# A new order of work ahead of the first FFN tile, and FFN passes over 704 columns, in a decoder layer

**Trace summary.** The page is one execution under the profiler, slowest core; times in us unless marked ns, Lnnn a source line. Parts: engine busy times, 40 slices in busy tenths (PEclk is TensorE's granted clock), DMA queues, the critical chain, the costliest instruction groups (busy, mean ns, idle before and its releaser), DMA issues.

```text
span 122.4 us, 1742 instructions
## 1 busy us (share of the span) xinstructions
PE 90.3 (74%) x509; PEld 66.6 (54%) x509; DVE 101.6 (83%) x205; ACT 83.4 (68%) x195; POOL 62.3 (51%) x97
## 2 busy tenths in 40 slices
PE   3857999979999949919999993252847566186980
PEld 3736666649969728719877682130424343144950
DVE  0468899999979999089574997989999999999962
ACT  3046878394899459957964699890595997747730
POOL 7067890019469988811905546068006977432300
PEclk9999999999999999995899999955586799955599
DMA  2999940000000046230000000000000011111012
GB/s 81 266 384 308 296 145 0 5 0 0 3 3 0 5 104 239 58 101 17 0 0 0 5 0 0 0 0 0 0 0 3 17 37 34 43 48 43 0 43 86
DMA packets 8403, 7.26 MB, mean 59 GB/s; under 512 B 1565, under 2 KB 7786, under 8 KB 8394
## 3 DMA queue, kind: packets, MB, share of 16 engines
q1 hardware_dynamic: 7466, 6.79, 18.3%
q0 software_dynamic: 192, 0.36, 0.9%
q10 hardware_dynamic: 736, 0.00, 0.3%
HBM read 5.74 MB, written 1.42 MB: 58 GB/s over the span
## 4 chain that ended last, share of the span: by engine, by line
PE 14%; ACT 13%; DVE 13%; issue 11%; POOL 4%; DVEq 0%; ACTq 0%; POOLq 0%
PE bank L585 3%; PE bank L475 3%; PE bank L463 2%; PE bank L593 2%; ACT area L861 2%; DVE area L1052 2%; ACT t_big L755 2%; ACT area L752 2%; PE bank L534 2%; DVE t_sb L1175 2%; ACT qtT L752 2%; POOL x_sb L383 2%; DVE x_sb L1151 2%; POOL area L401 1%; ACT squares L785 1%
## 5 line engine op out<-in xcount | busy, mean ns | idle before, releaser
L401 POOL TENSOR_TENSOR area<-area,wsb_gu 128x352 f32<-128x352 f32 x16 | 15.8, 1011 | 10.9 <-ACT area L861 7.6
L534 PE MATMUL bank<-qguT,qxT 128*128 128x352 bf16 x64 | 15.1, 375 | 2.0 <-DVE x_sb L1132 1.8
L585 PE MATMUL bank<-qwdT,qtT 128*128 128x256 bf16 x48 | 8.8, 334 | 9.4 <-ACT qtT L752 9.4
L463 PE MATMUL bank<-ident,area 128*128 128x128 f32 x80 | 11.3, 304 | 2.9 <-DVE area L1052 2.8
L463 PEld LDWEIGHTS bank<-ident,area 128*128 128x128 f32 x80 | 10.6, 214 | 3.6 <-DVE area L1052 3.3
L363 POOL TENSOR_SCALAR wgu_sb<-wgu_sb,w_inv 128x256 f32<-128x256 f32 x11 | 7.3, 679 | 8.7 <-ACT w_big L755 8.7
L585 PEld LDWEIGHTS bank<-qwdT,qtT 128*128 128x128 bf16 x48 | 4.8, 115 | 12.1 <-ACT qtT L752 11.1
L861 ACT ACTIVATE area<-area,z_scale 128x352 f32<-128x352 f32 x16 | 8.4, 580 | 4.2 <-DVE area L1163 2.8
L534 PEld LDWEIGHTS bank<-qguT,qxT 128*128 128x128 bf16 x64 | 6.9, 116 | 7.3 <-DVE x_sb L1132 2.2
L450 PE MATMUL bank<-wqkvT,z1T 128*128 128x384 f32 (+1 forms) x32 | 10.5, 483 | 0.0
L755 ACT ACTIVATE t_big<-t_sb,t_inv 128x704 bf16<-128x704 f32 x8 | 7.0, 879 | 4.4 <-DVE t_inv L1192 4.4
(11 more groups left out here) (134 smaller groups left out, 251.9 us busy)
## 6 DMA issues: line engine op xcount, KB each, us to landing
out_dram<-x_sb SPq DMA_DIRECT2D x8, 128.0 KB, 1.7
wd_sb<-in_L_ffn_w_down_dram SPq DMA_DIRECT2D x2, 352.0 KB, 5.5
wsb_gu<-scale_rows SPq DMA_DIRECT2D x2, 352.0 KB, 3.8
wgu_sb<-in_L_ffn_w_gate_dram SPq DMA_DIRECT2D x1, 640.0 KB, 7.9
wgu_sb<-in_L_ffn_w_up_dram SPq DMA_DIRECT2D x1, 640.0 KB, 6.0
x_sb<-in_x_dram SPq DMA_DIRECT2D x2, 256.0 KB, 3.8
x_sb<-in_x_dram SPq DMA_DIRECT2D x1, 512.0 KB, 6.7
ctx_sb<-in_ctx_dram SPq DMA_DIRECT2D x1, 512.0 KB, 8.2
```

The source lines that it names most:

```text
L401: gp.tensor_tensor(sg[:, n % 2, cols], sg[:, n % 2, cols], wsb_gu[:, 1, cols], ALU.mult).then_inc(sg_scaled, 1)
L463: last = pe.matmul(bank[banks[u]][:, (2 * c + j) * P:(2 * c + j + 1) * P], pv[:, h, first_pair[q] + k, c * P:(c + 1) * P], ident[:, :], st ...
L534: last = pe.matmul(bank[FFN_BANKS[k][a]][:, 0:FH], qxT[:, n, c, :], qguT[:, c, a, k * FH:(k + 1) * FH], start=(c == 0), stop=(c == KC - 1))
L585: last = pe.matmul(bank[b][:, 0:HID], qtT[:, n % 2, t, :], qwdT[:, t, :], start=(t == 0), stop=(t == FT - 1))
```

**Starting point.**

- time, median of 3 runs: 124.75 us (123.94 to 126.32)
- time of the profiled execution: 124.2 us
- its span: 122.4 us
- VectorE busy: 101.6 us (83%)
- TensorE busy: 90.3 us (74%)
- ScalarE busy: 83.4 us (68%)
- GpSimd busy: 62.3 us (51%)

**Computes.**

```python
x = x + attention(layernorm(x))                 # causal over the 4 positions, 16 heads of 16
x = x + cross_mix(layernorm(x), ctx)            # softmax((ctx Wq + bq)(ctx Wk + bk)^T), 256x256 per position
# FFN on z = layernorm(x), with weights of 704 rows
scale = max(|x|) / GLOBAL_DIV; xr = (x / scale)[:, idx]
scale_x = max(|xr|, axis=1) / 448.0; qx = fp8(xr / scale_x)        # also for t, and per row for W
g, u = qlinear(qx, w_gate), qlinear(qx, w_up)   # 256 -> 704
t = silu(g) * u
x = x + qlinear(quantise(t), w_down)            # 704 -> 256
```

**Change tried.** The eight PSUM banks become one tensor, the two gate banks lie side by side and so do the two up banks, and from tile 1 on `scale_gate`, `silu`, `scale_silu` and `activations` cover 704 columns in one instruction; the values over the scale and `sum_t` do so for all tiles but the last. The z values of both halves move from GpSimd (and ScalarE) to VectorE. GpSimd computes the inverse deviation of half 0 ahead of the indirect stores of the down weights. The order of calls changes on all four engines, and some banks with it.

```diff
-        FFN_BANKS = [(0, 1), (2, 3)]            # [pass][gate or up]
+        psum = es.enter_context(nc.psum_tensor("psum", [P, 8, 512], F32))
+        bank = [psum[:, i, :] for i in range(8)]
+        FFN_BANKS = [(0, 1), (2, 3)]            # [gate or up][pass]
+        def front_passes(n):
+            return ((0, FH), (FH, FF)) if n == 0 else ((0, FF),)
+        def back_passes(n):
+            return ((0, FF),) if n < NT - 1 else ((0, FH), (FH, FF))
+        LAST_DOWN_BANKS = {NT - 2: 3, NT - 1: 5}
-        QX_BANKS = [(0, 1), (4, 5)]
-        DOWN_T_BANKS, WEIGHT_BANKS = (0, 1), [(2, 3), (6, 7)]
+        QX_BANKS = [(2, 3), (4, 5)]
+        DOWN_T_BANKS, WEIGHT_BANKS = (0, 1), [(6, 7), (6, 7)]
+        X1T_BANKS = [(4, 5), (6, 7)]
 # GpSimd
+            inverse_deviation_2(0)
             file_down_rows()
-            inverse_deviation_2(0)
-            z_over_scale(0)
             inverse_deviation_3(0)
...
             scale_silu(0)
-            for n in range(NT + 1):
-                if n == 1:
-                    inverse_deviation_2(1)
-                if n + 1 < NT:
-                    scale_silu(n + 1)
-                if n == 1:
-                    z_over_scale(1)
-                if n == 2:
-                    inverse_deviation_3(1)
-                if 3 <= n:
-                    add_output(n - 3)
+            scale_silu(1)
+            inverse_deviation_2(1)
+            scale_silu(2)
+            scale_silu(3)
+            inverse_deviation_3(1)
+            for n in range(SEQ, NT):
+                scale_silu(n)
+                if n < NT - 1:
+                    add_output(n - SEQ)
+            gp.wait_ge(qt_ready, NT - 2)
+            add_output(NT - 5)
+            add_output(NT - 4)
+            gp.wait_ge(qt_ready, NT + 1)
+            add_output(NT - 3)
 # TensorE
             weights_T(0)
-            pe.wait_ge(x1_out, 2)
-            weights_T(1)
-            pe.wait_ge(qwT_out, 4)
             attention_T(1, (2, 3), 0)
             attention_T(1, (2, 3), 1)
             project(1, 0)
-            pe.wait_ge(x2_ready, 2)
+            pe.wait_ge(qwT_out, 4)
+            weights_T(1)
+            pe.wait_ge(attT_out, 4)
             rounded_T(0, 0, QX_BANKS[0][0])
             rounded_T(0, 1, QX_BANKS[0][1])
...
             gate(0)
             up(0)
+            gate(1)
             project(1, 1)
-            gate(1)
 # ScalarE
             cross_out(2)
+            squares_of_x1(0, 0)
+            pair_out(x1T, 0, 0, X1T_BANKS[0], x1T_ps, x1T_out)
             exp_scores(1)
             cross_out(3)
-            half_T(x1T, 0, (0, 1), x1T_ps, x1T_out)
-            squares_of_x1(0)
+            pair_out(x1T, 0, 1, X1T_BANKS[0], x1T_ps, x1T_out)
+            squares_of_x1(0, 1)
             act.activation(warm[:, :], ones[:, 0:1], ACT.Silu)
-            gate_up_weights(0)
             deviations(0)
             squares_of_deviations(0)
+            attention_out(1, 0, 2)
             z_over_scale(0)
-            attention_out(1, 0, 2)
+            attention_out(1, 1, 3)
+            gate_up_weights(0)
+            z_T(0, 0, QX_BANKS[0][0])
             gate_up_weights(1)
-            attention_out(1, 1, 3)
-            z_T(0, 0, QX_BANKS[0][0])
             z_T(0, 1, QX_BANKS[0][1])
             silu(0)
             silu(1)
 # VectorE
+            def z_values(h):
+                dve.wait_ge(z_inv_ready, h + 1)
+                for n in range(h * SEQ, (h + 1) * SEQ):
+                    v.tensor_scalar(z_val[:, n, :], dev_sb[:, n, :], z_inv[:, n:n + 1], None, ALU.mult
+                                    ).then_inc(z_val_ready, 1)
             def scale_gate(n):
-                for k in range(2):
+                for k, (lo, hi) in enumerate(front_passes(n)):
...
-                    v.tensor_tensor(g1[:, n % 2, cols], bank[FFN_BANKS[k][0]][:, 0:FH],
-                                    wsb_gu[:, 0, cols], ALU.mult).then_inc(g1_ready[k], 1)
+                    v.tensor_tensor(like_psum(g1[:, n % 2, :], lo, hi), ffn_psum(0, lo, hi),
+                                    like_psum(wsb_gu[:, 0, :], lo, hi), ALU.mult).then_inc(g1_ready, 1)
...
             probabilities(1)
-            up_difference()
+            weighted_values(1, (1, 2))
             add_cross(0, 0)
             add_cross(0, 1)
-            weighted_values(1, (1, 2))
+            weighted_values(1, (3,))
             z_scales(0)
-            weighted_values(1, (3,))
+            up_difference()
+            z_values(0)
             round_z(0)
             add_projection(1, 0)
...
             scale_gate(0)
-            add_projection(1, 1)
             scale_gate(1)
             for n in range(NT):
                 if 3 <= n and n + 2 < NT:
                     scale_gate(n + 2)
                 activations(n)
                 t_maximum(n)
+                if n == 0:
+                    add_projection(1, 1)
...
                 if n == 2:
+                    z_values(1)
                     round_z(1)
...
-                if n >= 2:
+                if 2 <= n < NT - 1:
                     scale_down(n - 2, bank[DOWN_BANK])
...
+            scale_down(NT - 3, bank[DOWN_BANK])
```

More of the change, by code:

```diff
@@ L161, in decoder_layer_kernel, with front_count, back_count, ffn_psum @@
         warm = sb("warm", [P, 1])
-        bank = [es.enter_context(nc.psum_tensor(f"bank{i}", [P, 512], F32)) for i in range(8)]
+        psum = es.enter_context(nc.psum_tensor("psum", [P, 8, 512], F32))
+        bank = [psum[:, i, :] for i in range(8)]
         FFN_BANKS = [(0, 1), (2, 3)]
+        def front_passes(n):
+            return ((0, FH), (FH, FF)) if n == 0 else ((0, FF),)
+        def front_count(n, k=0):
+            return k + 1 if n == 0 else n + 2
+        def back_passes(n):
+            return ((0, FF),) if n < NT - 1 else ((0, FH), (FH, FF))
+        def back_count(n, k=0):
+            return n + k + 1
+        def ffn_psum(a, lo, hi):
+            if hi - lo == FF:
+                return psum[:, FFN_BANKS[a][0]:FFN_BANKS[a][1] + 1, 0:FH]
+            return bank[FFN_BANKS[a][lo // FH]][:, 0:FH]
+        def like_psum(ap, lo, hi):
+            return ap[:, lo:hi].rearrange("p (k j) -> p k j", k=2) if hi - lo == FF else ap[:, lo:hi]
         QT_BANK, DOWN_BANK = 6, 7
+        LAST_DOWN_BANKS = {NT - 2: 3, NT - 1: 5}
         X1_BANKS = [(6, 7), (4, 5)]
         XM_BANKS = [(0, 1), (6, 7)]
-        QX_BANKS = [(0, 1), (4, 5)]
-        DOWN_T_BANKS, WEIGHT_BANKS = (0, 1), [(2, 3), (6, 7)]
+        QX_BANKS = [(2, 3), (4, 5)]
+        DOWN_T_BANKS, WEIGHT_BANKS = (0, 1), [(6, 7), (6, 7)]
+        X1T_BANKS = [(4, 5), (6, 7)]
         QKV_BANKS = [(0, 1, 2, 3), (2, 3, 4, 5)]
@@ L376, in file_down_rows @@
                     ).then_inc(qwdT_stored, 16)
[L378 to L384, removed]
             over_scale(0)
@@ L533, in gate_or_up @@
                 for c in range(KC):
-                    last = pe.matmul(bank[FFN_BANKS[k][a]][:, 0:FH], qxT[:, n, c, :],
+                    last = pe.matmul(bank[FFN_BANKS[a][k]][:, 0:FH], qxT[:, n, c, :],
                                      qguT[:, c, a, k * FH:(k + 1) * FH],
@@ L578, in down @@
                     pe.wait_ge(qwdT_in, 32)
-                b = DOWN_BANK if n < NT - 1 else 5
-                if 1 <= n < NT - 1:
+                b = LAST_DOWN_BANKS.get(n, DOWN_BANK)
+                if n == NT - 2:
+                    pe.wait_ge(t_ready, front_count(NT - 1))
+                elif 1 <= n < NT - 2:
                     pe.wait_ge(o1_ready, n)
@@ L700, in _ @@
             project(1, 0)
-            pe.wait_ge(x2_ready, 2)
+            pe.wait_ge(qwT_out, 4)
+            weights_T(1)
+            pe.wait_ge(attT_out, 4)
             rounded_T(0, 0, QX_BANKS[0][0])
             rounded_T(0, 1, QX_BANKS[0][1])
-            pe.wait_ge(attT_out, 4)
+            pe.wait_ge(x2_ready, 2)
             gate(0)
             up(0)
+            gate(1)
             project(1, 1)
-            gate(1)
             pe.wait_ge(qwT_out, 6)
-            for u in range(2):
-                residual_T(1, (6, 7), u)
+            residual_T(1, X1T_BANKS[1], 0)
             gate(2)
             up(1)
+            residual_T(1, X1T_BANKS[1], 1)
             mix(1, 0)
@@ L770, in deviations, with squares_of_x1 @@
                                    scale=-float(HID)).then_inc(dev_ready, 1)
[L772 to L776, removed]
+            def squares_of_x1(h, u):
+                act.wait_ge(x1_out, 2 * h + u + 1)
+                for n in range(h * SEQ + 2 * u, h * SEQ + 2 * u + 2):
                     act.activation(squares[:, n, :], x1_sb[:, n, :], ACT.Square, bias=row_sum[:, 0, n:n + 1],
@@ L797, in down_weights_out, with pair_out @@
                      ).then_inc(qwT_out, 1)
[L799 to L805, removed]
+            def pair_out(dst, h, u, banks, full, done):
+                act.wait_ge(full, 2 * h + u + 1)
+                n = h * SEQ + 2 * u
+                copy(dst[:, :, n * P:(n + 2) * P],
```

(86 more changed lines are left out.)

47 lines of the change are left out of this document (16 added, 31 removed).

**Predicted.** VectorE, almost gapless in the FFN tiles, was taken to set the end from about 40 us. Gains and costs summed as 2.5 - 0.8 + 1.5 - 1.2 + 0.6 + 0.8 = 3.4 us, giving 121.3 us, range 118.6 to 124.6.

**After the run.** Change in run time: -4.4%.

The changed kernel takes 118.85 us (median of 4 runs, 118.20 to 119.53) against 124.47 us before (4 runs): a ratio of 0.9563, 95% interval 0.9476 to 0.9650, so 5.6 us or 4.4% faster. The profiled execution took 119.25 us, with a span of 117.4 us. VectorE's busy time fell from 101.6 to 100.3 us only; its idle time inside the span fell from 20.8 to 17.1 us. What was won is mostly waiting.

A forecast was written before the change was run, and what follows sets the result against it.

The forecast's parts named there:

- the front: Ahead of the first FFN tile: refilled VectorE waits gain 2.5 of 6.7 us idle at the first scaled silu product.
- the wide passes: FFN tiles: 704-column operations replace 352-column pairs, about 0.07 us at each of three places and 8 tiles, some 1.5 us.
- the last tile: End of kernel: perhaps 0.8 us gained, as one scale_down leaves the queue ahead of the last activations.
- The second projection: Half 1's projection on VectorE, moved behind the first maximum: 0.8 us given back.
- The rival that was named: FFN tiles: whole-width silu, GpSimd product and activations wait for one another, 0.6 us a tile, 126.2 us; slower 0.10.
- The z values of half 1: VectorE's full FFN stretch: four z values cost 1.2 us; their removal from GpSimd may return some 0.6 us.

**Why the prediction was right, and where its terms were not.**

The forecast was 121.3 us (118.6 to 124.6), faster by over 2% with a chance of 0.62. The kernel takes 118.85 us against 124.47 us (ratio 0.9563, 0.9476 to 0.9650). Direction and place were right; the sum was 3.4 us, the gain 5.6 us. The time lies only 0.25 us inside the lower end of the range, and it got that near in part by luck: the front was put far too low, and terms that brought next to nothing (the wide passes, the last tile) made up for some of it.

**The main cause.** The new order of the queues ahead of the first FFN tile makes the kernel faster, not the wide passes. With all passes put back to 352 columns the changed kernel still takes 119.17 us (ratio 0.9581); with the wide passes alone the old kernel gets slower (ratio 1.0078, 1.0045 to 1.0112). Two parts of the order were priced by runs. The first is GpSimd's queue: before, it computed the inverse deviation, for which VectorE stood idle 3.48 us, behind six indirect stores. Taking it ahead of them alone gives 123.96 us (ratio 0.9933), and with the z values taken off GpSimd as well 122.54 us (ratio 0.9831). The second is VectorE's order around the first cross add: with it put back, the ratio is 0.9771, about 2.6 us of time lost against 0.9563. The parts don't add up, as each needs the others: with only the inverse deviation put behind the stores the kernel takes 124.45 us (ratio 0.9990), so all of the gain is gone. From 122.54 us to the 119.17 us with 352-column passes the whole rest of the order is at work; of its moves only VectorE's order around the cross add and the second projection were tried by themselves.

**The front: forecast 2.5 us, too small.** The prediction took from the waits ahead of the first tile a gain of 2.5 us at the first scaled silu product. The trace has GpSimd's first product at 65.74 us before and at 61.33 us after, 4.41 us earlier, of which 0.42 us was already won at the first projection add (41.54 and 41.12 us). This term was mis-sized. Its ground was that ScalarE copies the gate weights only behind both attention copies and the z magnitudes. That order is right, but the prediction did not ask when the attention copies come. What it missed is what the reorder gives TensorE: the weighted values now fill VectorE's wait, so TensorE gets the attention of half 1 early and runs its 40 transposes without a gap, in 5.10 us from 49.32 us on. With VectorE's old order around the cross add put back it waits 2.15 and 1.69 us among them, ScalarE waits 2.14 us for them with the gate weights' copy behind, and the first gate matmul starts at 61.69 instead of 59.02 us.

**Missed: 0.8 us ahead of 40 us.** From the maximum of the gate weights to the first projection add VectorE takes 28.87 us before and 28.12 us after. Two waits of it, 0.65 us for the exponentials of the context and 0.17 us for keys and values, are gone, as the reciprocals now stand behind the difference of the gate weights and ScalarE's order changed with them. The prediction's account began at 40 us. All four runs on the old order take 28.85 to 29.00 us here and all four on the new one 27.90 to 27.98, so it belongs to the order; no run isolated it.

**The second projection: forecast to cost 0.8 us behind the first maximum.** Put back ahead of tile 1's gate products, it makes VectorE wait 2.73 us and the stage from the first cross add to the activations of tile 0 is 1.82 us longer, but the stretch of the tiles behind is 1.13 us shorter; the time is 119.58 us (ratio 0.9554, 0.9485 to 0.9623), which can't be told from the changed kernel. So the cost in the stretch is real, 1.13 us, the front repays it, and the move brings at most some 0.7 us.

**The wide passes: forecast 1.5 us, measured 0.3 us, within the noise.** The 0.3 us are the changed kernel against the same with all passes at 352 columns. The price of one was right: 0.95 us for a pair of 352 columns, 0.89 us for one of 704. Between the activations of tiles 4 and 6, where VectorE has no gap in either, the kernel with 352-column passes takes 9.31 us and the changed one 8.99 us, 0.16 us a tile. The mistake was to multiply it by 8 tiles. VectorE's waits for TensorE at the gate products are longer with the wide passes: 1.60 against 1.30 us in tile 1, 0.87 against 0.57 in tile 3, 0.23 against none in tile 4 and 1.06 against 0.31 in tile 5, some 1.6 us in all. By the code a 704-column product needs both gate passes, and a gate pass can start only when VectorE has read both banks. The rival that was named (silu, GpSimd product and activations that wait for one another, 0.6 us a tile) does not show in the changed kernel, whose activations have no wait for GpSimd; its kin at the gate product does, in four tiles of eight, and takes the saving back.

By the Trainium skill, page "VectorE: DVE Perf Modes", section "The TRN2 errata — SBUF-src ops pay a fixed extra latency per instruction", an fp32 tensor_tensor of N columns lasts (N+151)/0.96 ns. By it 352 and 704 columns would take an estimated 524 and 891 ns. The rows have 516 ns for `scale_gate` before and 888 ns after, one of its two inputs in PSUM, and agree. Two durations less one would make the saving of a merge 157 ns, an estimate from the same formula. The trace differs in what that is worth: the second of a pair starts before the first's row ends (two take 0.95 us, not 1.03), so 0.06 us is left.

**The z values of half 1: forecast 1.2 us of cost and 0.6 us back.** The four take 1.13 us in the full stretch, as forecast. What comes back is larger: rounding half 1 took 3.77 us before (82.69 to 86.46) behind a wait of 0.27 us, and 2.78 us after (79.49 to 82.27), 1.26 us in all. The move about pays for itself.

**The last tile: forecast 0.8 us.** From the activations of tile 7 to the end it is 9.79 us before and 9.49 us after: 0.3 us. Even that is not safely the change's: the traces with the old end have 9.50 to 9.93 us here and those with the new one 9.23 to 9.91, by TensorE's granted clock. At 1.00 (2.4 GHz) the old end took 9.50 us and the new one 9.23, at 0.66 to 0.69 9.79 to 9.93 and 9.49 to 9.91. The ground was a misreading too: the output scaling that moved stood behind the activations of tile 7 (at 114.53 us, they at 110.48), not ahead of them.

**GpSimd's phase in tile 4, not forecast.** From the activations of tile 4 to those of tile 5 VectorE takes 6.29 us before, 6.28 us in the old order with the two moves (inverse deviation ahead of the stores, z values on VectorE), 5.09 us in the changed order with 352-column passes and 4.90 us with the wide ones. In the old order with wide passes it is 5.45 us, behind a wait of 0.48 us for GpSimd. VectorE's and GpSimd's rows before:

```profile
96.84 2.13 POOL L401 TENSOR_TENSOR area<-area,wsb_gu 128x352 f32<-128x352 f32 x2
...
98.09 0.89 DVE L1187 TENSOR_SCALAR t_scale<-fp_div,t_max 128x2 f32<-128x2 f32 x1
...
98.93 1.07 POOL L406 TENSOR_TENSOR x_sb<-o,x_sb 128x256 f32<-128x256 f32 x1
...
99.45 1.30 DVE L1207 SCALAR_TENSOR_TENSOR qt<-t_big,area 128x704 bf16<-128x704 bf16 x1
```

A scale of two columns that takes 0.22 us elsewhere takes 0.89 us here and ends with GpSimd's product (98.97 us); the difference that takes 0.89 us takes 1.30. In the new order the two products of GpSimd no longer come back to back, and the row reads

```profile
94.38 0.23 DVE L1209 TENSOR_SCALAR t_scale<-fp_div,t_max 128x2 f32<-128x2 f32 x1
```

The 1.2 us are a comparison of traces in which more than GpSimd's order differs; no run isolated them. From the activations of tile 0 to those of tile 7 it still takes longer after, 42.83 against 41.88 us, by what this stretch lost: the additions of the second projection moved into it (0.68 us), and four of its waits grew, for the second inverse deviation from 0.24 to 0.86 us and for TensorE at the gate products of tiles 3, 4 and 5 from 0.57 to 0.87, from none to 0.23 and from 0.16 to 1.06 us.

**What to carry to other kernels.**

Look behind a wait that ends on a queue, not on a computation: here six stores stood ahead of 1.3 us of work that everything waited for. Moving the work is only half of it; whatever else waits in that queue must leave it too (alone the move gave 0.7%, with the z values taken off the queue 1.7%), and the wait that is left wants work in it that another engine needs. Merging two instructions that run back to back saves what the pair takes from its first start to its last end less what the one takes (0.06 us here), not the fixed part of a length. And the merged one starts only when both its inputs are there, and frees both its banks late.

**What the runs showed of the hardware.**

VectorE and GpSimd hold each other up for whole instructions. The sum of two SBUF tensors over 1024 columns took 1.23 us alone, 1.84 us beside a 352-column GpSimd product and 2.58 us beside a 704-column one. The total moved little: the difference behind the sum took 1.90 us beside the second 352-column product and 1.29 us with none beside it. It works both ways: GpSimd's power over four columns takes 1.05 us on its own, 1.46 us in the changed kernel beside the weighted values, and 2.26 us with the up difference there, in rows of the kernel with VectorE's old order:

```profile
46.73 1.49 DVE L1142 SCALAR_TENSOR_TENSOR qgu<-w_big,wgu_sb 128x1280 bf16<-128x1280 bf16 x1
46.84 2.26 POOL L348 TENSOR_TENSOR rstd<-veps,neg_half 128x4 f32<-128x4 f32 x1
```

The Trainium skill, page "SBUF — State Buffer", section "Who interferes with whom", states that a VectorE instruction with two SBUF inputs contends with a GpSimd instruction that reads SBUF, and that the pair of ports is an exclusive lock. The rows agree: VectorE's up difference has two SBUF inputs and ends at 48.22 us, and GpSimd's power, 1.05 us on its own, ends 0.88 us later.

TensorE ran at a lower clock behind a long idle time. With the inverse deviation put back behind the stores it idled 4.80 us; the granted clock of 55 to 60 us was then 0.66, a mix of its two levels of 1.2 and 2.4 GHz, and 22 transposes took 4.22 us. With VectorE's old order it idled 2.15 us, ran 16 transposes in 2.05 us and idled 1.69 us; the same 22 then took 2.72 us at a granted clock of 1.00, the full 2.4 GHz. Two rows show no rule for when the clock falls.
